# Decoder layer on one core: attention outputs left untransposed, projections cut into terms, and the score mask written into the accumulators by ScalarE

## The edit

1. The mask: three accumulators get it once from TensorE at the start; after that ScalarE copies the mask (`mask_s`, bf16) into an accumulator after each exponential, and the score matmuls add to it. The mask matmuls at L616 and L619 go.
2. The outputs: `ps_o` is copied into one of two buffers and goes to DRAM as it is, row sums with it. The transposes and the division in the attention stage go. The cross stage loads the rows by head and element, so its transposes of them go too; it inverts all row sums at once, spreads them over the partitions with two matmuls for each piece, and multiplies on VectorE.
3. The projections: each is issued as three parts of four matmuls, at separate places of the plan; `v_sb` has three buffers instead of two.
4. In the cross stage the first energies come before the first turned outputs, and some semaphores are merged.

```diff
@@ attention_plan
-        at += [(t - 23.4, "proj_q", r), (t - 21.2, "proj_k", r), (t - 18.9, "load", r)]
+        at += [(t - 23.4, "proj_q", r, 2), (t - 21.4, "proj_k", r, 2), (t - 18.9, "load", r)]
+        at += [(t - (24.4, 23.9)[n], "part_q", r, n) for n in range(2)]
+        at += [(t - (22.4, 21.9)[n], "part_k", r, n) for n in range(2)]
         if r % 2 == 0:
-            at += [(t - 13.8 + n, "proj_v", r, n) for n in range(TILES)]
+            starts = (-19.0, -17.5, -11.0, -9.5) if r % PER_BATCH == 0 else (-19.0, -17.5, -12.0, -11.0)
+            for n, lead in enumerate(starts):
+                at += [(t + lead, "proj_v", r, n), (t + lead - 0.4, "part_v", r, n, 1), (t + lead - 0.8, "part_v", r, n, 0)]
...
-            at += [(t + 4 * g + 5.6, "pv", r, g), (t + 4 * g + 7.75, "o_t", r, g)]
+            at += [(t + 4 * g + 5.6, "pv", r, g), (t + 4 * g + 8.5, "o_out", r, g)]
...
+        def seed(eng, head, half):
+
+            e, width = 2 * head + half, COLS - T if half else T
+            eng.wait_ge(exp_done, e - 2)
+            out, src = ps_e[e % 3][:, 0:width], mask_s[:].rearrange("p a w q -> p (a w q)")[:, 0:width]
+            eng.activation(out, src, ACT.Copy).then_inc(seeded[half], 1)
@@ attention, sync
-                if kind == "o_t" and step[2] == GROUPS - 1:
-                    sp.wait_ge(norm_done, GROUPS * (r + 1))
...
+                if kind == "o_out":
+
+                    g = GROUPS * r + step[2]
+                    sp.wait_ge(o_copied, g + 1)
+                    h = (HR * r + 4 * step[2]) % HEADS
+                    sp.dma_start(o_dram[r // PER_BATCH, h:h + 4].rearrange("h d t -> (h d) t"), o_sb[:, g % 2]).then_inc(o_stored[g % 2], 16)
@@ attention, scalar
                         act.activation(probs[:, head % SLOTS, c0:c1], ps_e[e % 3][:, 0:c1 - c0], ACT.Exp).then_inc(exp_done, 1)
+                        if e >= 1 and e + 2 < 2 * B * HEADS:
+                            seed(act, (e + 2) // 2, half)
...
-                    if g >= 1:
-                        wait_full(act, ("o_t", (g - 1) // GROUPS, (g - 1) % GROUPS))
-                    act.activation(o_sb[:], ps_o[:], ACT.Copy).then_inc(o_copied, 1)
+                    if g >= 2:
+                        act.wait_ge(o_stored[g % 2], 16 * (g // 2))
+                    act.activation(o_sb[:, g % 2], ps_o[:], ACT.Copy).then_inc(o_copied, 1)
@@ attention, vector
-                if kind == "o_t":
-
-                    g = GROUPS * r + step[2]
-                    ps, (bank, nth) = wait_full(dve, step), bank_of[step]
-                    heads = ps[:].rearrange("p (i h c) -> p i h c", i=TILES, h=4)
-                    dve.reciprocal(r_den[:, g % 2], heads[:, :, :, DK]).then_inc(den_done, 1)
...
@@ attention, tensor
-            pe.wait_ge(const_done, 10)
+            pe.wait_ge(const_done, CONSTS)
+            for i in range(3):
+                pe.matmul(ps_e[i][:], id_b[:], mask_s[:].rearrange("p a w q -> p (a w q)"), start=True, stop=True)
...
+                    w, ends = "qkv".index(kind[-1]), kind[:4] == "proj"
+                    piece = 2 if ends else step[-1]
+                    whole = ("proj_" + kind[-1], r, step[2] if w == 2 else 2)
+                    if piece == 0:
+                        pe.wait_ge(w_lo_done, w + 1)
+                        pe.wait_ge(x_hi_done, r // PER_BATCH + 1)
+                        take_bank(whole)
...
                         if e >= 3:
-                            pe.wait_ge(exp_done, e - 2)
+                            pe.wait_ge(seeded[half], (e - 2 + half) // 2)
...
-                                           q_st[0:MROWS, r % STACKS, h, j * P:j * P + width], start=j % 2 == 0, stop=False,
+                                           q_st[0:MROWS, r % STACKS, h, j * P:j * P + width], start=False, stop=j % 2 == 1,
                                            skip_group_check=True)
-                        c1 = c0 + width
-                        right = mask_e[:].rearrange("p w q -> p (w q)")
-                        if c1 == T:
-                            right = right.unsqueeze(1).broadcast_to([P, 2, 2 * P])
-                            mm = pe.matmul(ps_e[e % 3][:].rearrange("p (a w) -> p a w", a=2), id_b[:], right, start=False, stop=True, skip_group_check=True)
-                        else:
-                            for a0, width in ((0, 2 * P), (2 * P, P)):
-                                mm = pe.matmul(ps_e[e % 3][:, a0:a0 + width], id_b[:], right[:, 0:width], start=False,
-                                               stop=True, skip_group_check=True)
...
-                if kind == "o_t":
-                    g = GROUPS * r + step[2]
-                    ps, full = take_bank(step)
-                    pe.wait_ge(o_copied, g + 1)
-                    for i in range(TILES):
-                        mm = pe.transpose(ps[:, i * P:(i + 1) * P], o_sb[:, i * P:(i + 1) * P], c.id_f[:])
-                    mm.then_inc(full, 1)
@@ cross_plan
-    plan = turned("o_t", 0) + energies(0) + rows("o_proj", 0) + turned("a_t", 0) + energies(1)
+    plan = energies(0) + turned("o_t", 0) + rows("o_proj", 0) + turned("a_t", 0) + energies(1)
@@ cross, sync
+            def load_o(b):
+
+                for k in range(KC):
+                    heads = o_dram[b, k * HEADS // KC:(k + 1) * HEADS // KC]
+                    sp.dma_start(on_sb[:, b % 2, k], heads[:, 0:DK].rearrange("h d t -> d h t")).then_inc(on_in[b % 2], 16)
+
+            sp.dma_start(den[:], o_dram[:, :, DK].rearrange("b h t -> (b h) t")).then_inc(den_in, 16)
@@ cross, vector
+            dve.wait_ge(den_in, 16)
+            dve.reciprocal(den[:], den[:]).then_inc(den_inv, 1)
+            dve.wait_ge(w_hi_done, 3)
+            low(den[:], den_hi[:], den_lo[:])
...
+                if kind == "o_t":
+                    n, k = turn_no[step[:2]], step[2]
+                    dve.wait_ge(full[bank], nth + 1)
+                    dve.wait_ge(on_in[b % 2], 16 * KC * (b // 2 + 1))
+                    dve.tensor_tensor(on_sb[:, b % 2, k], on_sb[:, b % 2, k], ps[bank][:], ALU.mult).then_inc(div_done, 1)
...
@@ cross, tensor
+                if kind == "o_t":
+                    spread = id_r[:, KC * b + step[2]].rearrange("p d h -> p (d h)")
+                    pe.wait_ge(w_lo_done, 2)
+                    for m, part in enumerate((den_hi, den_lo)):
+                        mm = pe.matmul(out[:], spread, part[:], start=m == 0, stop=m == 1)
...
```

More of the change, by code:

```diff
@@ L37 @@
 ROWS_S = D // PIECES
+CONSTS = 16
 NEG = -1e30
@@ L128, in attention @@
     plan, times = attention_plan()
-    general = [s for s in plan if s[0] in ("proj_q", "proj_k", "proj_v", "max_t", "o_t", "entry_w", "entry_v", "entry_s")]
+    general = [s for s in plan if s[0] in ("proj_q", "proj_k", "proj_v", "max_t", "entry_w", "entry_v", "entry_s")]
     bank_of = {s: (n % 2, n // 2) for n, s in enumerate(general)}
     s_order = {s: n for n, s in enumerate(s for s in plan if s[0] == "score_max")}
-    vector_plan = later(plan, times, ("proj_q", "proj_k", "o_t", "entry_v", "entry_s", "split_x"), ("proj_v", "max_t", "entry_w"), 0.4)
+    vector_plan = later(plan, times, ("proj_q", "proj_k", "entry_v", "entry_s", "split_x"), ("proj_v", "max_t", "entry_w"), 0.4)
     p_order = {s: n for n, s in enumerate(s for s in plan if s[0] in ("proj_q", "proj_k"))}
@@ L164, in attention @@
         mask_e = sb("mask_e", [P, 2, P], BF16)
+        mask_s = sb("mask_s", [P, 2, 2, P], BF16)
         id_b = sb("id_b", [P, P], BF16)
@@ L192, in attention @@
         x_loaded, x_hi_done = sem("x_loaded"), sem("x_hi_done")
[L193 to L194 removed]
+        x_lo_done = sem("x_lo_done")
+        const_done, ones_done, o_cleared = sem("const_done"), sem("ones_done"), sem("o_cleared")
         g_full = [sem(f"g_full{i}") for i in range(2)]
@@ L203, in attention @@
         m_step, e_full, exp_done = sem("m_step"), sem("e_full"), sem("exp_done")
-        pv_done, o_copied, den_done, norm_done = (
-            sem("pv_done"), sem("o_copied"), sem("den_done"), sem("norm_done"))
+        seeded = [sem(f"seeded{i}") for i in range(2)]
+        pv_done, o_copied = sem("pv_done"), sem("o_copied")
         o_stored = [sem(f"o_stored{i}") for i in range(2)]
@@ L273, in _ @@
                     sp.wait_ge(x_lo_done, r)
-                    sp.wait_ge(x_lo_pool, 1)
+                    sp.wait_ge(const_done, CONSTS + 1)
                     for i in range(2):
@@ L306, in _ @@
         def _(pool):
[L307 to L312, removed]
+            pool.memset(c.id_f[:], 0.0).then_inc(const_done, 1)
+            pool.memset(mask[:], 0.0).then_inc(const_done, 1)
+            pool.memset(after[:], 1.0).then_inc(const_done, 1)
+            pool.memset(mask_e[:], 0.0).then_inc(const_done, 1)
+            pool.memset(ones_b[:], 1.0).then_inc(const_done, 1)
+            pool.wait_ge(const_done, 5)
             pool.affine_select(out=c.id_f[:], in_=c.id_f[:], compare_op=ALU.not_equal, fill=1.0, base=0,
@@ L333, in _ @@
```

(108 more changed lines are left out.)

65 lines of the change are left out of this document (24 added, 41 removed).

## What the kernel has to compute

```python
def _sliding_window_attention(x, Wq, Wk, Wv, Wo, n_heads=32, window=128):
    ...                                  # q, k, v: [B, H, T, dk], blocks of 128 queries
    scores = jnp.einsum('bhnrd,bhncd->bhnrc', qb, kw) * scale   # 128 queries x 256 keys
    dist = bs + r - c
    valid = (dist >= 0) & (dist <= window) & (key_global >= 0)
    scores = jnp.where(valid[None, None], scores, jnp.finfo(scores.dtype).min)
    probs = jax.nn.softmax(scores, axis=-1)
    out = jnp.einsum('bhnrc,bhncd->bhnrd', probs, vw)
    out = out.reshape(B, H, T, dk).transpose(0, 2, 1, 3).reshape(B, T, D)
    return out @ Wo.T
...
x = _layernorm(x + attn(x)); x = _layernorm(x + xattn(x, ctx)); x = _layernorm(x + ffn(x))
```

## Baseline

| | |
|---|---|
| time, median of 3 runs | 955.33 us (951.48 to 960.54) |
| the profiled execution | time 949.55 us, span 946.7 us |
| busy, share of the span | PE 713.8 us (75%), PEld 545.6 (58%), DVE 556.8 (59%), ACT 334.9 (35%), POOL 185.9 (20%) |
| mean granted clock of TensorE | 0.89 |
| first cross-stage work on TensorE | at 485.57 us |
| last scatter of expert entries issued | at 445.34 us |

### One profiled run, no edit

The page is one execution under the profiler, slowest core; times in us unless marked ns, Lnnn a source line. Parts: engine busy times, 40 slices in busy tenths (PEclk is TensorE's granted clock), DMA queues, the critical chain, the costliest instruction groups (busy, mean ns, idle before and its releaser), DMA issues. The chain is left out here.

```text
span 946.7 us, 14608 instructions
## 1 busy us (share of the span) xinstructions
PE 713.8 (75%) x4933; PEld 545.6 (58%) x4933; DVE 556.8 (59%) x1971; ACT 334.9 (35%) x589; POOL 185.9 (20%) x184
## 2 busy tenths in 40 slices
PE   4569898898989989998948788888731299999300
PEld 3437576575767657675526666666621278888300
DVE  5366666666766776667317676777649922222265
ACT  4105344343444434435623323222145433333113
POOL 2000110001012233332011010101012332231384
PEclk9789899998999999899969999999955599999755
DMA  6657566764568665544061131111035355555476
GB/s 221 134 117 157 145 146 173 172 138 139 138 164 181 131 126 108 112 83 59 25 227 63 67 93 63 45 45 44 21 136 161 105 159 167 164 166 146 123 243 210
DMA packets 68986, 121.14 MB, mean 128 GB/s; under 512 B 14067, under 2 KB 37363, under 8 KB 65843
## 3 DMA queue, kind: packets, MB, share of 16 engines
q1 hardware_dynamic: 56323, 101.08, 39.5%
q0 software_dynamic: 10288, 18.75, 8.5%
q10 hardware_dynamic: 2304, 0.40, 0.3%
HBM read 75.66 MB, written 44.04 MB: 126 GB/s over the span
## 5 line engine op out<-in xcount | busy, mean ns | idle before, releaser
L468 DVE CUSTOM_DVE_ANT_0 masked<-ps_s,mask 128x256 bf16<-128x256 f32 (+1 forms) x512 | 172.0, 386 | 131.8 <-PE ps_s L590 125.6
L404 ACT ACTIVATE probs<-ps_e 128x512 f32<-128x512 f32 (+1 forms) x256 | 125.3, 543 | 102.2 <-PE ps_e L616 87.9
L590 PE MATMUL ps_s<-k_st,q_st 96*128 96x256 bf16 (+1 forms) x512 | 88.3, 271 | 36.1 <-DVE n_max L468 26.3
L609 PE MATMUL ps_e<-q_st,k_st 99*128 99x256 bf16 (+1 forms) x512 | 93.9, 265 | 1.4 <-DMA q_st<-m_part 1.0
L1276 DVE TENSOR_TENSOR l_lo<-ps_x,l_hi 128x512 fp32r<-128x512 f32 x39 | 27.0, 691 | 98.4 <-ACT l_hi L1177 98.4
L345 POOL DMA_INDIRECT s_dram<-e_value,e_index x32 | 50.8, 1588 | 119.0 <-DMA s_dram<-e_value,e_index 106.5
L590 PEld LDWEIGHTS ps_s<-k_st,q_st 96*128 96x128 bf16 x512 | 35.9, 100 | 60.8 <-DVE n_max L468 37.9
L609 PEld LDWEIGHTS ps_e<-q_st,k_st 99*128 99x128 bf16 x512 | 48.7, 100 | 28.5 <-issue 5.7
L652 PE MATMUL ps_o<-probs,v_sb 128*17 128x256 f32 (+1 forms) x1024 | 59.9, 378 | 0.3 <-ACT probs L404 0.3
L1142 POOL DMA_INDIRECT xg<-x_dram,pair_token x39 | 38.8, 995 | 90.2 <-PE ps_x L1328 76.0
L577 PE MATMUL ps_g<-x_hi,w_hi 128*128 128x512 f32 x128 | 41.7, 452 | 15.9 <-ACT x_hi L370 11.5
(11 more groups left out here) (224 smaller groups left out, 1486.9 us busy)
## 6 DMA issues: line engine op xcount, KB each, us to landing
parts_dram<-parts SPq DMA_DIRECT2D x32, 384.0 KB, 2.6
y_dram<-s_raw SPq DMA_DIRECT2D x39, 256.0 KB, 2.0
s_dram<-x_raw SPq DMA_DIRECT2D x16, 512.0 KB, 4.8
s_raw<-s_dram SPq DMA_DIRECT2D x16, 512.0 KB, 4.1
k_st<-parts_dram SPq DMA_DIRECT2D x16, 384.0 KB, 5.8
q_st<-parts_dram SPq DMA_DIRECT2D x16, 384.0 KB, 7.4
x_raw<-in_x_t SPq DMA_DIRECT2D x4, 1024.0 KB, 12.0
k_st<-parts_dram SPq DMA_DIRECT2D x16, 256.0 KB, 7.8
```

The costliest lines, as they stand in the source:

```text
L404: act.activation(probs[:, head % SLOTS, c0:c1], ps_e[e % 3][:, 0:c1 - c0], ACT.Exp).then_inc(exp_done, 1)
L468: last = dve.tensor_tensor_reduce(out=masked[:, s % 2, n * width:(n + 1) * width], in0=ps_s[s % 2][:, n * width:(n + 1) * width], in1=mask ...
L590: mm = pe.matmul(ps[:, n * width:(n + 1) * width], q_st[0:ROWS, r % STACKS, h, i * P:(i + 1) * P], k_st[0:ROWS, r % STACKS, h, (i + 1) * P ...
L609: mm = pe.matmul(ps_e[e % 3][:, c0:c0 + width], k_st[0:MROWS, r % STACKS, h, j * P:(j + 1) * P], q_st[0:MROWS, r % STACKS, h, j * P:j * P ...
```

## A guess before measuring

TensorE was taken to bound the attention stage, with ScalarE coming close behind after the change. From 955 us, 48 off in attention, 8 added in the cross stage and no change in the experts gave 915 us, between 893 and 939.

## Timing with the edit

Run time went up by 2.3%.

The changed kernel took 972.99 us in the median (967.26 to 974.51), the kernel before 953.4 us beside it: a ratio of 1.0229, 95% interval 1.0186 to 1.0273, so slower by 1.9 to 2.7%. The forecast was 915 us. The profiled execution has a span of 972.8 us, against 946.7 us.

The account below looks back on a forecast made before the run.

Parts of the forecast that it names:

- 48 us off the attention stage: Attention stage: a round takes 23.4 us, 3.4 us less, over nearly 15 rounds, about 48 us off.
- 8 us added in the cross stage: Cross stage: gives back 8 us, from added VectorE multiplications, the inversion and the new order at its start.
- The experts: Expert stage: no change in time.
- In the attention stage TensorE is the limit.: Attention stage: TensorE is busy 90.6 of 100 us, VectorE 72.2, ScalarE 41.6; ScalarE's waits are for TensorE.
- nearly 15 rounds for the steady state: Attention stage: the saving of 3.4 us a round holds over nearly 15 rounds.
- its round of 26.8 us: Attention stage before: a round of 8 heads takes 26.8 us, about 24.3 us of TensorE and 2.5 us of gaps.
- The mask costs TensorE 3.1 us a round, the transposes 0.9 us.: Attention stage: taking the mask and transposes off TensorE saves 3.1 and 0.9 us a round.
- the forecast allowed 0.6: Attention stage: TensorE waits 0.6 us a round more than before, where a projection or output is copied in between.
- ScalarE gets 8.7 us a round, 19.8 us in all.: Attention stage: mask copies cost what exponentials of equal width do, 8.7 us a round on top of about 11.1.
- TensorE's 20.3: Attention stage: after the change TensorE needs 20.3 us a round, with ScalarE close behind.
- The cross stage: 16 multiplications of 0.7 us, half of 11 us on the path, and 2 us at the start, 8 us in all.: Cross stage: VectorE's multiplications add 11 us, half on the path; inversion and new order add 2 us; put at 8 us.
- The way to the other side: Attention stage: ScalarE becomes the limit, taking turns with TensorE; a round takes 27.5 us, near 974 us; slower: 0.07.

## Looking back

### Why the prediction was wrong

The kernel was forecast 38 us faster (915 us) and came out 20 us slower. Of its sum two terms failed: 48 us off the attention stage (measured 0), and 8 us added in the cross stage (measured 26). The experts were unchanged, as forecast.

**The main cause.** Two pieces of work were moved into queues where others wait behind them. The mask on ScalarE costs the whole kernel 20 us: with it back on TensorE, all else as changed, the kernel took 953.1 us instead of 973.0, and with the mask on ScalarE as the only change it took 981.4 us against 952.4. The multiplication by the inverted row sums, put right ahead of its output projection in VectorE's queue, costs another 24 us: without it the kernel took 949.3 us. With it kept, but done together with the split of the outputs one step earlier in the plan, the kernel took 935.9 us. The untransposed outputs and split projections do gain 23 us in the attention stage; against them stand 23 us that the mask takes there and 26 us in the cross stage, which makes the 26 us between the two profiled executions (20 us between the medians).

**"In the attention stage TensorE is the limit."** Right for the middle rounds (busy 225 of 250 us before) and only for them. The forecast took nearly 15 rounds for the steady state (its 48 us are 14 times 3.4 us), and its round of 26.8 us is an average that mixes in some of the last ones: by the output copies a middle round took 27.9 us and each of the last four 16.7 us. In the last four hardly any projections are left (their last matmul starts 3 to 5 us into the first of the four). There TensorE has little to give, and ScalarE's copies show: with the mask on ScalarE it is busy 15.0 us a round instead of 8.6, and the round grows by as much, from 14.1 to 20.4 us, 25 us in the four rounds.

**"The mask costs TensorE 3.1 us a round, the transposes 0.9 us."** As work this was nearly right; as time it wasn't. In the middle rounds TensorE's busy time per round went from 25.7 us at a clock of 0.96 to 24.5 us at 0.89, in work at full clock (busy time times clock) from 24.7 to 21.6 us, 3.0 of the 4.0 us forecast. The parts of the projections cost about 0.5 us of it: with whole projections it was 21.2 us. Idle time grew from 2.3 to 3.4 us a round, 1.1 us where the forecast allowed 0.6. What it had no term for is the clock: the time lost to it went from 1.0 to 2.8 us a round. Saved work, more idling and a lower clock come to nothing, 27.9 and 27.8 us a round. I held TensorE's clock for given. In the last four rounds the clock was low where TensorE paused often: with the mask back on TensorE it paused 7 times and the clock was 1.00, in the changed kernel 35 times and it was 0.76. In the middle rounds pauses alone don't order it: with the mask back on TensorE there were 12 pauses and a clock of 0.93, before the change 23 and 0.96. What sets it there stays open.

**"ScalarE gets 8.7 us a round, 19.8 us in all."** Nearly right in size: copies of 605 and 505 ns against the 597 and 486 taken, and 18.1 us busy in a middle round, since copy and exponential overlap a little (the copies' own times add up to 140 us, ScalarE's busy time grew by 112 us). The Trainium skill, page "VectorE: DVE Perf Modes", section on the TRN2 errata, gives ScalarE 224 cycles and one for each element at 1.2 GHz from buffer to buffer, which is an estimate of 613 ns for 512 columns; the 605 ns measured here, written into an accumulator, are near it. The failing step was to compare 19.8 with TensorE's 20.3 and allow 0.6 us for waits. ScalarE takes its work in one fixed order, and each exponential behind a copy comes later. That the load alone is enough for the loss was shown by making the same copies between buffers that nobody reads, with the mask on TensorE: 972.4 us, against 953.1 us without the copies. In the changed kernel the scores also wait for a copy (36 us of TensorE's waits in the stage) and the mask matmuls are gone; together the two come to nothing (973.0 us), but they weren't tried apart. The page "TensorE: Matmul & The Clock Gate", section on the array's architecture, of the Trainium skill says that ScalarE's queue is strictly first in, first out; the traces agree: all 253 copies stand between the exponentials where the program puts them.

**"The cross stage: 16 multiplications of 0.7 us, half of 11 us on the path, and 2 us at the start, 8 us in all."** The multiplications took 0.68 us each, as said. The step that failed was to price them by their length. Before, the first matmuls of the output projection needed only ScalarE's upper parts, and TensorE stood there for 0.4 us at the first batch and 1.1 us at each other. Now they need VectorE four times, behind all that is queued there. TensorE stood for 8.5 us at the first batch and 6.8 us at each other, 29 us, and each time its first four matmuls took 2.04 us instead of 1.17. With the multiplication left out 8.8 us of the waits remained (5.4 at the first batch) and the stage was 20.7 us shorter; with it moved ahead of the mixing three of the four were gone. The 5 us that the stage still loses without the multiplication weren't taken apart.

**The way to the other side.** The forecast named it: ScalarE becomes the limit, a round of 27.5 us, 974 us. The time is that, but by another sum. The middle round of 27.8 us is mostly TensorE's (busy 24.5 us at the lower clock, ScalarE 18.1). Only in the last four do the two take turns as that way said, each busy 15.0 of 20.4 us. And the cross stage, which that way had at 8 us, lost 26 us. That the time came out near 974 us is luck. It had a chance of 0.07. The profile had shown two signs: the last rounds went at 16.7 us each, and ScalarE's new total of 19.8 us a round is above that.

Left open: why the mask alone, on the kernel before, costs more (34 us of the stage) than on the changed one (23 us); there ScalarE's output copy also waits for the transposes, but that wasn't tried apart, and the ends of a stage in two single profiles can differ by 10 us. Nor was it tried what the whole gains with the mask on TensorE and the outputs ahead of the mixing together.

### What to carry to other kernels

Price moved work stage by stage: an engine with room on average (ScalarE busy 42 of 100 us of the attention stage before) can be the limit in the last rounds, where the others run out of work. When an operation goes to another engine, ask not how long it is but what is queued ahead of it there and who waits behind it: sixteen multiplications that last 11 us cost 24 us, and moving twelve of them with their split one step earlier in the plan made the kernel 37 us faster, part of which isn't explained. Work taken off TensorE, without removing what it waits for, turned here into idle time and a lower clock.

### What the hardware showed

- In the last rounds of the changed kernel TensorE stood 34 times between 388 and 472 us, 0.2 to 1.1 us each but for one of 2.7 us. From 412 us on the granted clock went to and fro between its two levels, 1.2 and 2.4 GHz, and averaged 0.78 over that stretch; 32 output matmuls took 3.19 us at the lower level (below) and 1.71 us at the full clock, in the kernel before. With the mask matmuls in, nobody waiting for the copies, the same ScalarE load and TensorE busy for the same 62 us, it stood 18 times and the clock was 0.95. So TensorE did more matmuls in less time there; whether the matmuls themselves or the missing waits kept the clock up isn't shown.

```profile
454.61 0.61 PE L617 MATMUL ps_e<-q_st,k_st 99*128 99x256 bf16 x2 [0.62 <-ACT ps_e L234]
455.40 0.50 PE L617 MATMUL ps_e<-q_st,k_st 99*128 99x256 bf16 x2 [0.18 <-ACT ps_e L234]
455.83 3.19 PE L651 MATMUL ps_o<-probs,v_sb 128*17 128x256 f32 x32
```

- The inversion of 512 columns on VectorE took 3.35 us, five times a multiplication of the same width (0.68 us); one of 256 columns took 1.75 us, and those of 16 columns before 0.25 us.
